# Filler products on TensorE at five more places of an eight-core transformer kernel

**Profile.** One profiled execution on the slowest core, in us unless ns is written; L12 is line 12 of the kernel. 1 busy time (PEld: TensorE's weight loads), 2 busy tenths in 40 slices (PEclk: granted clock), 3 DMA queues, 4 the chain that ended last, 5 costly groups with the idle time before them and its releaser, 6 DMA issues. The chain is left out here.

```text
span 597.2 us, 11871 instructions; the slowest of 8 cores (590.6 to 597.2 us)
## 1 busy us (share of the span) xinstructions
PE 561.5 (94%) x4498; PEld 457.7 (77%) x4498; DVE 383.0 (64%) x827; ACT 353.1 (59%) x760; POOL 66.7 (11%) x75
## 2 busy tenths in 40 slices
PE   6999899989999999798899999999898999999896
PEld 5777799974644444486589999997688999997674
DVE  4668646565899998004546778845555778845557
ACT  3465666741376777642546687743468798853360
POOL 0485454300000000000000000000000000000011
PEclk8999999995999999999979999999998999999988
DMA  7883000008910000009632956532005746100000
GB/s 206 237 273 135 20 1 2 2 21 269 275 47 1 2 2 2 1 1 295 206 80 74 310 184 213 208 142 90 1 1 168 255 150 225 51 2 2 1 1 18
DMA packets 44230, 62.31 MB, mean 104 GB/s; under 512 B 7727, under 2 KB 37260, under 8 KB 43982
## 3 DMA queue, kind: packets, MB, share of 16 engines
q1 hardware_dynamic: 44174, 61.56, 32.8%
HBM read 57.83 MB, written 5.03 MB: 105 GB/s over the span
## 5 line engine op out<-in xcount | busy, mean ns | idle before, releaser
L2164 DVE TENSOR_REDUCE self_mp<-ps 128x1 f32<-128x512 f32 x128 | 81.2, 685 | 11.4 <-PE ps L2032 8.8
L2136 ACT ACTIVATE self_pr<-ps 128x1024 f32<-128x1024 f32 x64 | 65.4, 1025 | 26.2 <-PE ps L2097 26.2
L1636 DVE TENSOR_TENSOR f_hl<-ps,f_hh 128x256 fp32r<-128x256 f32 x112 | 47.5, 424 | 50.4 <-ACT ps L1588 44.5
L1478 PE MATMUL ps<-f_xh,f_w1h 128*128 128x256 f32 x224 | 65.1, 291 | 0.0
L1478 PE MATMUL ps<-f_w2h,f_hh 128*128 128x256 f32 x224 | 64.1, 286 | 0.2 <-DVE f_hl L1636 0.2
L1479 PE MATMUL ps<-f_xl,f_w1h 128*128 128x256 f32 x224 | 63.8, 285 | 0.0
L1480 PE MATMUL ps<-f_xh,f_w1l 128*128 128x256 f32 x224 | 63.8, 285 | 0.0
L1480 PE MATMUL ps<-f_w2h,f_hl 128*128 128x256 f32 x224 | 63.7, 284 | 0.0
L1479 PE MATMUL ps<-f_w2l,f_hh 128*128 128x256 f32 x224 | 63.7, 284 | 0.0
L1478 PEld LDWEIGHTS ps<-f_xh,f_w1h 128*128 128x128 f32 x224 | 43.1, 192 | 0.5 <-issue 0.3
L1478 PEld LDWEIGHTS ps<-f_w2h,f_hh 128*128 128x128 f32 x224 | 42.9, 192 | 0.6 <-DVE f_hl L1636 0.4
(11 more groups left out here) (381 smaller groups left out, 1278.3 us busy)
## 6 DMA issues: line engine op xcount, KB each, us to landing
raw<-in_f_w SPq DMA_DIRECT2D x38, 1024.0 KB, 8.9
raw<-in_fa_w SPq DMA_DIRECT2D x2, 1024.0 KB, 13.9
self_kk<-self_keys SPq DMA_DIRECT2D x1, 2048.0 KB, 13.7
bias_table<-bias_by_offset SPq DMA_DIRECT2D x2, 616.0 KB, 9.2
x_tok<-in_x_rows SPq DMA_DIRECT2D x4, 256.0 KB, 5.9
square_a_sb<-in_square_a SPq DMA_DIRECT2D x1, 1024.0 KB, 9.7
rows_a<-in_rows_a SPq DMA_DIRECT2D x1, 1024.0 KB, 12.4
square_slots<-in_square_s SPq DMA_DIRECT2D x1, 1024.0 KB, 16.0
```

The costliest lines, as they stand in the source:

```text
L1478: pe.matmul(out, st_h, mv_h, start=first, stop=False, skip_group_check=True)
L1636: dve.tensor_tensor(hl[:, f % RING, :], full, hh[:, f % RING, :].bitcast(F32), ALU.subtract).then_inc(h_split, 1)
L2136: act.activation(pr[:, step // 2 % 2, :, heads[0]:heads[0] + 2, :].rearrange("p k h q -> p h k q"), m.ps[:, 2 * (step % 2):2 * (step % 2) ...
L2164: dve.tensor_reduce(mp[:, g % 2, i, j, half:half + 1], source, AX, ALU.max).then_inc(misc_free, 1)
```

**Timings so far.**

- time of the kernel, median of 2 runs: 625.72 us (602.43 and 649.0)
- profiled execution: 599.38 us
- its span, slowest core (7): 597.2 us
- spans of the other cores: 590.6 to 595.3 us
- mean granted clock: 0.966 (core 7) to 0.982 (core 3)
- busy on core 7: TensorE 94%, VectorE 64%, ScalarE 59%, GpSimd 11%

**Task.**

```python
x = x + xattn0(ln(x), ctx)   # self value product, 16-head cross attention, FFN of 1024
x = x + ffn0(ln(x))          # 32-head self-attention over 1024 rows, then experts by position
x = x + xattn1(ln(x), ctx)   # 16 heads, masked
x = x + ffn1(ln(x))          # router, 8 experts, the 4 best of each row
x = x + xattn2(ln(x), ctx)   # 16 heads, bias by relative position
x = x + ffn2(ln(x))          # router, 8 experts, the 2 best of each row
x = x + xattn3(ln(x), ctx)   # 16 heads, masked keys
x = x + ffn3(ln(x))          # one network in fixed point
```

**Patch.** Five calls of `hold_clock` are added: six products at the end of the first block, six behind the selection of the self-attention, and in each of the three later attentions three at unit 3 behind the values and four before the second half is projected.

```diff
@@ -836,6 +836,7 @@
         turn4(pe, 3)
         hold_clock(pe, m, 3, 5)
         keys_of(pe, 3)
+        hold_clock(pe, m, 6, 5)
@@ -1273,10 +1274,13 @@
         def beside(eng, n, step):
 
+            if n == last and step == "values":
+                hold_clock(eng, m, 3, 7)
             if n == last + 2 and step == "values":
                 after.project(eng, 0)
 
         attention.units_tensor(pe, beside)
+        hold_clock(pe, m, 4, 5)
         after.project(pe, 1)
         after.turn(pe, 0)
         hold_clock(pe, m, 6, 5)
@@ -2062,6 +2066,7 @@
             mm.then_inc(v_full, 1)
 
         pick_first()
+        hold_clock(pe, m, 6, 7)
```

**Forecast.** Where the change acts, TensorE's granted clock was taken as the bound: 5.5 + 2.5 + 2.5 - 2.2 = 8.3 us on the slowest core, lowered to 6 us, giving 594 us against 599.4 and 602.4 before; range 586 to 605.

**After the run.** Run time went down by 1.2%.

| | before | after |
|---|---|---|
| median of the runs | 599.36 us (10 runs) | 591.29 us (11 runs) |
| ratio | | 0.9884, 95% interval 0.9854 to 0.9914 |
| slowest core of the profiled execution | 597.2 us (core 7) | 589.1 us (core 4) |
| all cores | 590.6 to 597.2 us | 584.2 to 589.1 us |
| granted clock, mean of a core | 0.966 to 0.982 | 0.985 to 0.997 |

The kernel became faster by 1.2%, some 7 us (599.4 x 0.0116); the two medians lie 8.1 us apart. That is a change of 2% or less, and clear of noise.

The account below looks back on a forecast made before the run.

Parts of the forecast that it names:

- The fall behind the first barrier: At the first block's border, about 45% of about 12.5 us lost to half clock; filling the gaps regains 5.5 us.
- The falls in two later attentions: From the second half's projection to the router, first and third later attention: filling the 1.16 us gap regains 2.5 us each.
- one fall might come back later in the same stage: Expected that one fall stays or returns later in its stage, part of why 8.3 us became a 6 us gain.
- The price of the added products: Cost on the path at the border and in three later attentions: 1.0 + 3 x 0.4 = 2.2 us.
- 0.5 us for each border place and 0.4 us for each attention: Border sixes may outlast the wait, 0.5 us each; three products inside each attention delay about 0.4 us, four before projection free.
- The way to the other side: Falls come anyway, somewhere later; every added product runs at half clock on the path, costing 3 to 4 us: 605 us.

**Why the prediction came out as it did.**

The main cause of the measured outcome is the granted clock of TensorE: the added products fill idle time in which TensorE had nothing to run (behind the first block a gap of 1.69 us at the barrier and a second of 1.27 us ahead of the first unit; in a later attention 1.16 us ahead of the projection), and the clock then stays at 2.4 GHz over work that TensorE alone bounds, where it had been 1.2 GHz for 7 to 17 us at a time behind the first barrier (for example with the same four records in 2.07 us before and 1.13 after).

**The fall behind the first barrier (5.5 us lost on the slowest core by the prediction): right.** From the first selection product to the first score product that core took 25.5 us before and 19.7 after; on all eight cores the time is 19.7 us now, where it was 22.6 to 26.7. With the six products behind the selection alone the kernel took 0.9951 of before, with the six ahead of the barrier alone 0.9989, which is no difference. Added work as such does not do it: with the same twelve products in the middle of busy work, 5 and 10 us behind the second gap, the clock fell on every core as before, and the kernel took 1.0008 of before. Those products came after the fall had begun; that work close ahead of a gap is not enough is shown by the six products ahead of the barrier alone, which left only the second gap (1.27 us) open, and the clock fell on all six cores compared. The kernel with the border alone had one execution that can be compared (596.2 us), so the border's own share of the gain has no interval.

**The falls in two later attentions (2.5 us each by the prediction): nearly right in the first, given back in the third.** The prediction scaled this from twelve records in 2.77 us instead of 1.50, over 7 us; that working gives 3.2 us (46% of 7), not 2.5. The measured loss was smaller than both, in part because the slower work took up a wait of 0.50 us for VectorE that the kernel after has in this stretch. The first gained 2.1 us on the slowest core (10.9 to 8.8 us from projection to router). The third gained 1.8 us up to the last network, and the last stage then took 2.3 us more (18.7 to 21.0 us), since its last products now ran at half clock. The prediction had said that one fall might come back later in the same stage; it did, one stage on, on four of eight cores. Why the late fall shifted is open: with the products ahead of the second projection alone it met two cores of eight, with the seven products of each attention but none at the border one.

**The price of the added products (2.2 us): mis-sized; it measured 0.5 us.** Ahead of the barrier they cost nothing: from the last keys' products to the selection it is 3.64 us with them and 3.66 without, because TensorE waited there for other engines and arrived in time. Behind the selection they cost 0.2 us (2.86 against 2.66 us from the selection to the first unit). Ahead of the second projection they cost nothing (1.77 us from the last values product group to the projection, both times). At unit 3 they cost 0 in the first attention and 0.15 us in each of the others (6.77 against 6.62 us from the turn ahead of them to the projection). The prediction's charge of 0.5 us for each border place and 0.4 us for each attention had counted work that mostly fitted into a wait.

**The slowest core.** The prediction added up 8.3 us for core 7 and took 2.3 us off, because a fall would stay or come back and other cores would come to set the end. Core 7 did get shorter by 8.3 us (597.2 to 588.9), but that the sum was met is luck: the third attention gave nothing instead of 2.5 us, the price was 1.7 us lower, and the stretch from the first router to the last projection, for which the sum has no term, gave 1.1 us (259.7 to 258.6). In it core 7 of the kernel before had a fall, with a granted clock of 0.62 from 460 to 464 us, and after it had none there; nothing was added at that place, and whether the change removed it or it came from other timing is open. Other cores hardly took over the end: core 4 ended 0.2 us behind core 7, and all cores drew together. The slowest was 4.6 us above the median core before and 2.5 after, in the mean of the compared executions; the mean core gained 6.1 us (592.7 to 586.7), the slowest 7.7 (597.0 to 589.2). With the attentions' products alone the mean core gained 2.5 us and the slowest 4.4, for a ratio of 0.9921; so that part was worth more than a look at one stage of a typical core says.

Of the 2.7 us between the forecast of 594 us and the 591.3 measured, about 1 us is gain (6 forecast, 7 by the ratio); most of the rest is the start: the forecast began near 600 us, and the executions of the kernel before that the ratio compares average 598.2.

**The way to the other side**, falls that come anyway while each added product runs at half clock on the path, did not occur in the places that were filled, but the last stage shows its first half: there the clock falls with or without the change.

The Trainium skill, TensorE: Matmul & The Clock Gate, Part 1 (The HAM clock gate), says that a clock gate moves TensorE between two states, half and full rate, and that its monitor runs freely, without regard to the kernel's start. On the cores compared the traces agree on the first: the same four records of values took 2.07 or 1.13 us, and 1.77 where the clock changed in between. With the second it fits that cores of one program lost 3 to 7 us at the border in the same execution (22.6 to 26.7 against 19.7 us); no run here varied the start by itself. The same page, in its section on HAM oscillation, tells of falls by waits for DMA; here they came by waits of 1.69 us for a barrier, at which the last work before it was that of VectorE, and of 1.27 us for VectorE itself.

**What to carry to other kernels.**

Look for stretches with a granted clock under 1.00 and then at the waits just before them, not at the busy share, which was 4.00 of 4.00 in the slow stretch. Filler products belong into the wait itself and no longer than it: there they cost 0 to 0.2 us, while the same products put 5 us behind the gap prevented nothing. In a kernel timed by its slowest core, weigh a cause that meets only some cores by what it does to the slowest, and look at all cores before and after.

**What the runs showed of the hardware.**

- The shorter of two neighbouring waits mattered more: with the 1.69 us wait closed and the 1.27 us one left, the clock fell on all six cores compared; the other way round it held on five of eight.
- Between the two waits TensorE worked for 1.4 us (133.15 to 134.53 us) on products with 32 rows in use. This did not keep the clock from falling. Whether their few rows matter was not tried.
- A fall lasted longer than the waits ahead of it: on core 1 of the kernel before, the clock was 0.50 from 134 to 150 us, with TensorE busy without a pause from 138 us on:

```profile
138.00:142.00 4.00, 4.00 (x11) 2.37 (x10) 2.27 (x4) 0.40 (x2) 0.00 (x0) 0.50 0.74 208
142.00:146.00 4.00, 4.00 (x11) 2.01 (x9) 1.59 (x3) 0.64 (x2) 0.00 (x0) 0.50 1.00 373
146.00:150.00 4.00, 4.00 (x10) 2.28 (x9) 2.09 (x4) 0.52 (x2) 0.00 (x0) 0.50 0.87 255
```

  On core 0 of the same execution the same work was back at 1.00 by 146 us. What sets the length is open.
